# Edge MLP of a four-layer graph network: the gather adds the node rows onto a slot that already holds the edge product

### What does this kernel compute?

```python
def _L1_gnn_ref(x, edge_index, edge_attr, W1, b1, g1, be1, W2, b2, Wu, bu, gu, beu):
    row, col = (edge_index[0], edge_index[1])
    msg_in = jnp.concatenate([x[row], edge_attr], axis=-1)     # 106250 edges, 128 + 32 features
    h = msg_in @ W1 + b1                                       # 256 hidden
    h = jax.nn.gelu(_layernorm(h, g1, be1), approximate=False)
    msg = h @ W2 + b2
    agg = jax.ops.segment_sum(msg, col, num_segments=x.shape[0])
    u = jnp.concatenate([x, agg], axis=-1) @ Wu + bu
    u = jax.nn.gelu(_layernorm(u, gu, beu), approximate=False)
    return u + x

edge_index = jnp.stack([src, dst])
x = _layernorm(x + _L0_gnn_ref(...))     # graph attention
x = _layernorm(x + _L1_gnn_ref(...))     # edge MLP: the change is here
x = _layernorm(x + _L2_gnn_ref(...))     # relational layer
x = _layernorm(x + _L3_gnn_ref(...))     # graph attention
```

### What does the change do?

TensorE's product of the edge features no longer goes to an addition. ScalarE copies the first half of it into the slot, VectorE the second; the gather waits for both and adds the table's rows to what lies in the slot. The waits for a free slot move from the gather to the two copies. ScalarE's squares wait for the gather instead of the addition, and all stages behind the gather, the load of the one-hot matrices and the node work included, get a lag that is three (AHEAD) greater. Squares do not wait for halves any more. The general path ("slow"), which the input does not take, keeps the addition.

```diff
--- before.py
+++ after.py
@@ -40,6 +40,7 @@
 INDEX_AT = 7
 APART = 5
 WEIGHTS_FIRST = -7
+AHEAD = 3
 ONE, AS = F, F + 1
 TAB = AS + 2 * H
 SUMS = AS + H
@@ -1461,7 +1462,7 @@
 def mlp_pass(net):
 
     nc, sh, a = net.nc, net.sh, net.ins
-    names = ["always", "weights_in", "onehot", "summed", "added", "edge_product", "pre", "deviation",
+    names = ["always", "weights_in", "onehot", "summed", "added", "edge_product", "act_filled", "dve_filled", "pre", "deviation",
              "scaled", "hidden", "w1e_zero", "unit_in", "w2_turned", "w2_copied", "w2u", "w2u_ready",
              "x_turned", "xt_ready", "node_product", "variance", "rooted", "factors", "inner_normed", "node_scaled", "activated", "normed", "index_in", "pool_passed", "sp_passed", "dve_passed", "act_passed", "pe_passed"]
     with phase(net, names, ["gathered"], RING, ["operands_in", "hot_in"], HALF) as s:
@@ -1534,7 +1535,7 @@
             pieces = [(load_unit_weights, WEIGHTS_FIRST)]
 
             def fast():
-                drive(sh, [(load, 0), (load_hot, 0)], pieces)
+                drive(sh, [(load, 0), (load_hot, AHEAD + 1)], pieces)
 
             def slow():
                 slow_visits(sp, sh, load_slow, None)
@@ -1544,11 +1545,12 @@
         @s.block.gpsimd
         def _(pool):
             def gather(n):
-                wait(pool, s.summed, n - RING + 1)
+                pool.wait_ge(s.act_filled, n + 1)
+                pool.wait_ge(s.dve_filled, n + 1)
                 for t in range(T):
                     pool.indirect_dma_start(
                         out=rows[:, n % RING, t, :], out_offset=None, in_=net.mlp_table[:, :],
-                        in_offset=bass.IndirectOffsetOnAxis(ap=net.src_i[:, n, t:t + 1], axis=0),
+                        in_offset=bass.IndirectOffsetOnAxis(ap=net.src_i[:, n, t:t + 1], axis=0), compute_op=ALU.add,
                     ).then_inc(s.gathered[n % RING], 16)
 
             def gather_slow(g):
@@ -1583,9 +1585,10 @@
                 dve.drain()
                 nc.vector.tensor_tensor(rows[:, slot, :, :], rows[:, slot, :, :], over_tiles(p_affine[:, 1, :], T, HID), ALU.add).then_inc(s.scaled, 1)
 
-            def pre(n):
-                dve.wait_ge(s.gathered[n % RING], (n // RING + 1) * 16 * T)
-                add_product(n % RING, 2 * n)
+            def fill(n):
+                dve.wait_ge(s.edge_product, 2 * n + 2)
+                wait(dve, s.summed, n - RING + 1)
+                nc.vector.tensor_copy(rows[:, n % RING, T // 2:T, :], p_pre[1][:, :, :]).then_inc(s.dve_filled, 1)
 
             def scale(n):
                 dve.wait_ge(s.deviation, n + 1)
@@ -1664,7 +1667,7 @@
                 refine(nc, scales[:, unit.u % 2, :], shifts[:, unit.u % 2, :], work[:, unit.u % 2, :, :], unit.tiles)
                 dve.drain().then_inc(s.factors, 1)
 
-            pieces = [(copy_w2t, WEIGHTS_FIRST + 2), (join, 4), (inner_factors, 6), (node_affine, 7), (residual, 8), (outer_factors, 10)]
+            pieces = [(copy_w2t, WEIGHTS_FIRST + 2), (join, 4 + AHEAD), (inner_factors, 6 + AHEAD), (node_affine, 7 + AHEAD), (residual, 8 + AHEAD), (outer_factors, 10 + AHEAD)]
             nc.vector.memset(eps[:, :], EPS)
             nc.vector.memset(w1e[:, :, :], 0.0)
             dve.drain().then_inc(s.w1e_zero, 1)
@@ -1683,7 +1686,7 @@
             dve.drain().then_inc(s.always, 1)
 
             def fast():
-                drive(sh, [(pre, 0), (add, 3), (scale, 1)], pieces)
+                drive(sh, [(fill, 0), (add, 3 + AHEAD), (scale, 1 + AHEAD)], pieces)
 
             def slow():
                 slow_visits(dve, sh, slow_group, slow_window)
@@ -1692,24 +1695,29 @@
 
         @s.block.scalar
         def _(act):
-            def squares(slot, done):
+            def squares(slot):
                 for t in range(T):
-                    if t % (T // 2) == 0:
-                        act.wait_ge(s.pre, done + t // (T // 2) + 1)
                     nc.scalar.activation(junk[:, t, :], rows[:, slot, t, :], ACT.Square, accum_out=stats[:, slot, 0, t:t + 1])
                 act.drain()
                 nc.scalar.activation(stats[:, slot, 0, :], stats[:, slot, 0, :], ACT.Sqrt, scale=1.0 / HID, bias=eps[:, 0:1]).then_inc(s.deviation, 1)
 
             def square(n):
                 wait(act, s.scaled, n - RING + 1)
-                squares(n % RING, 2 * n)
+                act.wait_ge(s.gathered[n % RING], (n // RING + 1) * 16 * T)
+                squares(n % RING)
+
+            def fill(n):
+                act.wait_ge(s.edge_product, 2 * n + 1)
+                wait(act, s.summed, n - RING + 1)
+                nc.scalar.copy(rows[:, n % RING, 0:T // 2, :], p_pre[0][:, :, :]).then_inc(s.act_filled, 1)
 
             def gelu(n):
                 act.wait_ge(s.scaled, n + 1)
                 nc.scalar.activation(rows[:, n % RING, :, :], rows[:, n % RING, :, :], ACT.Gelu).then_inc(s.hidden, 1)
 
             def slow_group(g):
-                squares(0, 2 * g)
+                act.wait_ge(s.pre, 2 * g + 2)
+                squares(0)
                 act.wait_ge(s.scaled, g + 1)
                 act.sem_inc(s.act_passed, 1)
                 nc.scalar.activation(rows[:, 0, :, :], rows[:, 0, :, :], ACT.Gelu).then_inc(s.hidden, 1)
@@ -1746,8 +1754,9 @@
                 end.then_inc(s.normed, 1)
 
             def fast():
-                weave(sh, [(inner_normalise, 7, True), (outer_normalise, 11, True), (square, 0, False), (inner_root, 5, True), (outer_root, 9, True),
-                           (gelu, 1, False), (node_gelu, 8, True), (copy_x, 2, True)])
+                weave(sh, [(fill, 0, False), (inner_normalise, 7 + AHEAD, True), (outer_normalise, 11 + AHEAD, True), (square, AHEAD, False),
+                           (inner_root, 5 + AHEAD, True), (outer_root, 9 + AHEAD, True),
+                           (gelu, 1 + AHEAD, False), (node_gelu, 8 + AHEAD, True), (copy_x, 2 + AHEAD, True)])
 
             def slow():
                 slow_visits(act, sh, slow_group, None)
@@ -1764,9 +1773,10 @@
             def edges(n):
 
                 pe.wait_ge(s.operands_in[n % HALF], (n // HALF + 1) * 16)
-                for half in range(2):
-                    wait(pe, s.pre, 2 * n - 1 + half)
-                    products(n % HALF, half)
+                wait(pe, s.act_filled, n)
+                products(n % HALF, 0)
+                wait(pe, s.dve_filled, n)
+                products(n % HALF, 1)
 
             def add_up(n):
                 k, half = n % 2, n % HALF
@@ -1810,7 +1820,7 @@
                 end.then_inc(s.node_product, 1)
 
             def pieces(fast):
-                return [(make_w2u, WEIGHTS_FIRST + 2), (turn_x, 2), (lambda unit: multiply(unit, fast), 4)]
+                return [(make_w2u, WEIGHTS_FIRST + 2), (turn_x, 2 + AHEAD), (lambda unit: multiply(unit, fast), 4 + AHEAD)]
 
             def slow_group(g):
                 pe.wait_ge(s.index_in, (g + 1) * 48)
@@ -1827,7 +1837,7 @@
                 end.then_inc(s.summed, 1)
 
             def fast():
-                drive(sh, [(edges, 0), (add_up, 2)], pieces(True))
+                drive(sh, [(edges, 0), (add_up, 2 + AHEAD)], pieces(True))
 
             def slow():
                 slow_visits(pe, sh, slow_group, slow_window)
```

### Where does the old version spend its time?

The page is one execution under the profiler, slowest core; times in us unless marked ns, Lnnn a source line. Parts: engine busy times, 40 slices in busy tenths (PEclk is TensorE's granted clock), DMA queues, the critical chain, the costliest instruction groups (busy, mean ns, idle before and its releaser), DMA issues. The chain is left out here.

```text
span 4577.4 us, 52500 instructions
## 1 busy us (share of the span) xinstructions
PE 3031.1 (66%) x15416; PEld 2726.3 (60%) x15416; DVE 2524.6 (55%) x5402; ACT 1291.0 (28%) x3452; POOL 3176.3 (69%) x3346
## 2 busy tenths in 40 slices
PE   5777777775778778878683444444444777777775
PEld 4766766664677677767542343434343667666675
DVE  4555555554888888888672121121123555655655
ACT  0001101101787787878650000000000111111111
POOL 5777777775777777777016777777774777777775
PEclk7666666666999999899796566666666666666655
DMA  7555555554555555555152222222223444444442
GB/s 186 163 169 169 169 168 167 168 172 125 166 169 162 169 168 163 169 163 159 39 203 78 55 56 58 55 56 58 55 56 82 113 110 116 111 110 117 110 116 64
DMA packets 284252, 567.56 MB, mean 124 GB/s; under 512 B 108713, under 2 KB 157099, under 8 KB 283947
## 3 DMA queue, kind: packets, MB, share of 16 engines
q0 software_dynamic: 119808, 280.51, 24.3%
q1 hardware_dynamic: 157082, 278.92, 17.9%
q10 hardware_dynamic: 7056, 4.56, 0.4%
HBM read 466.16 MB, written 97.56 MB: 123 GB/s over the span
## 5 line engine op out<-in xcount | busy, mean ns | idle before, releaser
L837 POOL DMA_INDIRECT rows<-gat_table,src_i x1664 | 1571.4, 944 | 522.9 <-issue 521.4
L1549 POOL DMA_INDIRECT rows<-mlp_table,src_i x832 | 790.4, 950 | 304.1 <-issue 289.0
L1251 POOL DMA_INDIRECT rows<-rel_table,rel_i x832 | 785.1, 944 | 308.5 <-issue 308.5
L1118 PE MATMUL p_adc<-adw,hot_t 128*128 128x8 f32 x3328 | 648.0, 332 | 503.3 <-DVE hot_t L877 502.3
L1118 PEld LDWEIGHTS p_adc<-adw,hot_t 128*128 128x128 f32 x3328 | 632.9, 292 | 567.0 <-DVE hot_t L877 565.5
L1408 PE MATMUL p_sum<-hot,rows 128*128 128x128 f32 x1664 | 381.7, 422 | 615.5 <-issue 589.7
L1126 PE MATMUL p_sum<-rows,hot 128*128 128x133 f32 x3328 | 759.0, 416 | 12.1 <-DVE rows L903 12.0
L1408 PEld LDWEIGHTS p_sum<-hot,rows 128*128 128x128 f32 x1664 | 356.9, 326 | 640.7 <-issue 640.7
L1126 PEld LDWEIGHTS p_sum<-rows,hot 128*128 128x128 f32 x3328 | 713.2, 318 | 14.2 <-DVE rows L903 14.2
L1778 PE MATMUL p_sum<-hot,rows 128*128 128x128 f32 x3328 | 462.5, 306 | 218.3 <-ACT rows L1709 218.3
L1778 PEld LDWEIGHTS p_sum<-hot,rows 128*128 128x128 f32 x3328 | 448.2, 219 | 249.1 <-ACT rows L1709 247.5
(11 more groups left out here) (244 smaller groups left out, 3284.9 us busy)
## 6 DMA issues: line engine op xcount, KB each, us to landing
drow<-in_dst_rows SPq DMA_DIRECT2D x208, 512.0 KB
hot_table<-hot SPq DMA_DIRECT2D x104, 512.0 KB, 2.9
hot<-hot_table SPq DMA_DIRECT2D x104, 512.0 KB, 3.8
rows<-gat_table,src_i POOLq DMA_INDIRECT x1664
rel_table<-tab SPq DMA_DIRECT2D x49, 512.0 KB, 2.6
rows<-mlp_table,src_i POOLq DMA_INDIRECT x832, 2.8
eat<-in_edge_t SPq DMA_DIRECT2D x104, 128.0 KB
rows<-rel_table,rel_i POOLq DMA_INDIRECT x832, 2.5
```

The costliest lines, as they stand in the source:

```text
L837: pool.indirect_dma_start(out=rows[:, n % RING, t, :], out_offset=None, in_=net.gat_table[:, :], in_offset=bass.IndirectOffsetOnAxis(ap=ne ...
L1118: end = nc.tensor.matmul(p_adc[k][:, t, 0:2 * H], hot_t[:, k, t * P:(t + 1) * P], adw[:, half, :], start=True, stop=True)
L1251: pool.indirect_dma_start(out=rows[:, n % RING, t, :], out_offset=None, in_=net.rel_table[:, :], in_offset=bass.IndirectOffsetOnAxis(ap=ne ...
L1549: pool.indirect_dma_start(out=rows[:, n % RING, t, :], out_offset=None, in_=net.mlp_table[:, :], in_offset=bass.IndirectOffsetOnAxis(ap=ne ...
```

### How fast was the old version?

| what | before |
|---|---|
| time, median of three | 4584.58 us (4582.7 to 4588.02) |
| time of the profiled execution / its span | 4579.19 us / 4577.4 us |
| PE busy | 3031.1 us (66%) |
| DVE busy | 2524.6 us (55%) |
| ACT busy | 1291.0 us (28%) |
| POOL busy | 3176.3 us (69%) |
| packets of the software DMA queue | 24.3% of 16 engines' span, 280.51 MB |

### What happened to the run time?

The kernel now needs 10.1% more time.

| | before | after |
|---|---|---|
| time, median of eight | 4584.7 us (4582.7 to 4588.73) | 5049.99 us (5048.13 to 5051.51) |
| ratio after / before | | 1.1013, 95% interval 1.1001 to 1.1025 |
| time of the profiled execution / its span | 4579.19 / 4577.4 us | 5049.03 / 5047.3 us |
| PE busy | 3031.1 us (66%) | 3150.2 us (62%) |
| DVE busy | 2524.6 us (55%) | 2406.6 us (48%) |

A forecast was written before the change was run, and what follows sets the result against it. GpSimd's gathers were taken to bound the edge MLP at 1040 us; -55 (work behind the last gather) - 15 (waits) + 17 (later start) gave about -50 us, so 4535 us, range 4515 to 4740.

The forecast's parts named there:

- GpSimd alone sets the pace afterwards: Edge MLP: with VectorE relieved and ScalarE at 8.9 us a group, only GpSimd's 10.0 us a group would set the pace.
- A gather stays at 1.25 us with its gap, 1040 us for all of them: Edge MLP on GpSimd: 950 ns of work plus 0.30 us issue gap per gather, 10.0 us a group, 104 groups.
- The case against: Adding gathers read their destination: issues a quarter longer (200 us), or doubled DMA share sets pace; about 4735 us; slower 0.43.
- The first gather starts 17 us later: Edge MLP start: the first gather can't start at 1126.7 but waits for the first product, losing 17 us.
- The work behind the last gather shrinks by 55 us: Edge MLP end: after the last gather only its own group's work, some 25 us instead of 80, remains.
- Moving half the product to ScalarE and shedding one VectorE operation of 1.2 us gives 50 us: Edge MLP: two VectorE additions become one VectorE copy (1.2 us) and one ScalarE copy (1.0 us); about -50 us in sum.
- the fills run far enough ahead: Edge MLP: with eight slots and later stages three groups behind, copies into slots would be early enough for GpSimd.
- 15 us of waits: Edge MLP: GpSimd's present waits for sums, 15 us, would mostly vanish.

### Why was the prediction wrong?

The prediction was 4535 us with a range up to 4740; the kernel took 5049.99 us, ratio 1.1013 (1.1001 to 1.1025). The main cause: GpSimd sets the pace of the edge MLP before and after, and a gather that adds occupies it for 1.550 us (median) instead of 0.946. 832 x 0.604 = 502 us. In the changed kernel with the addition taken out of the gather and all else left, the time was 4578.3 us; with the addition put into the old kernel's gather, and only the slots zeroed at the start besides (some 17 us), it was 5048.6 us. The rest of the account: GpSimd's waits between the first and the last gather fall from 15.1 to 2.5 us, the first gather starts 19.6 us later after the start of the edge MLP's stage, the work behind the last one is 50.4 us shorter, and the layer ahead takes 9.5 us more.

- **GpSimd alone sets the pace afterwards**: right. After its first gather it waits 2.5 us in all, instead of 15.1 before, and ScalarE waits 570.9 us for gathers.
- **A gather stays at 1.25 us with its gap, 1040 us for all of them**: the step that failed, and it carries the whole outcome. A gather with its gap took 1.86 us, and from the first to the last they took 1545.8 us. No row had shown an adding gather; the sum took it as a plain one, and a higher price stood only in the case against.
- **The case against, an issue longer by a quarter (0.24 us each, 200 us) or transfers that set the pace, 4735 us**: the first half has the place right and the size wrong. The measured addition is 0.604 us, 64% of the 0.946 us of work, and so the time lies far above the range's upper end of 4740 us. That the reading of the destination is the reason, as the prediction had it, no run shows. The second half is wrong. The packets of one gather do take twice the time, 15.0 us of one DMA engine instead of 7.2 (estimates: the software queue's share of 16 engines over 600 us, 50.6% for 324 gathers and 35.8% for 479). But the DMA share rose only from 0.54 to 0.65, and in the kernel that adds only half of each row it was 0.44 and the instruction took the same 1550 ns.
- **The first gather starts 17 us later**: right, 19.6 us counted from the stage's start.
- **The work behind the last gather shrinks by 55 us**: right in size in the changed kernel, 50.4 us, but not for the reason given. There GpSimd is so slow that every engine behind it keeps up: in the old kernel with the adding gather, which has neither the fills nor the longer lags, the work behind the last gather was 54.0 us against 52.8, so the fills and lags do not earn it.
- **Moving half the product to ScalarE and shedding one VectorE operation of 1.2 us gives 50 us**: wrong in size even with a plain gather, 7.5 us (ratio 0.9983, 0.9973 to 0.9993). The operations have the forecast sizes, 1.22 and 1.00 us, and ScalarE's load is near the forecast one (187.3 us busy of 210, or 9.0 us a group). What failed is "the fills run far enough ahead": after the first gather GpSimd waits 29.6 us for the fills, where the sum had its 15 us of waits mostly vanish, and 43.9 us lie between the last gather and the last sum instead of 25. That the fills are late because they wait in order behind old groups and node work is read from the trace of one such wait; no run changed that order.

What goes on inside GpSimd in the added 0.6 us stays open. It does not go by bytes (half the bytes, same time). The queue records 144 packets for an adding gather and 48 for a plain one. The number of packets alone does not settle it: the plain gathers of the relational layer, with 32 packets, take 944 ns, and those of the edge MLP, with 48, take 946. No run changed the number of rows. The Trainium skill, "DMA: Bandwidth & Descriptors", section "Anatomy of one DMA — SWDGE (gpsimd) path", calls the generation of descriptors small and variable against a fixed cost of about 2 us that is mostly the receipt of the write. In this kernel the gathers overlap: where the trace gives the landing of an adding one, it comes 3.0 to 4.8 us after the issue, while the next gather starts after 1.86 us. So that receipt is hidden, and the time on GpSimd itself is what counts: 0.946 or 1.550 us an instruction, by measurement, with the gap of 0.30 us, is the stage's pace.

### What carries over to other kernels?

An addition folded into a gather is not free where the engine that issues the gathers sets the pace: price it on that engine, by one run of the old kernel with only the gather's form changed, before rebuilding a pipeline around it. Moving work off the second-busiest engine pays only as far as the order of work on the others lets it, here 7.5 us of some 50 hoped for; a fill placed ahead of a gather still stands in its engine's order behind older work. To tell the cost of issuing from the cost of moving, halve the bytes and keep the rows: if the instruction's duration stays while the DMA share falls, the bytes are not the cause. A look at the first instruction behind a long pause then tells whether a full queue is.

### What did the runs show of the hardware?

The plain gathers of the layer ahead of the edge MLP are slower in every kernel whose edge MLP holds an adding gather, though their code is the same and they run before any addition. By source line, before and after:

```profile
L837 POOL DMA_INDIRECT rows<-gat_table,src_i x832: 940/944/1100, 50.8 to 1088.4; - x167
```

```profile
L838 POOL DMA_INDIRECT rows<-gat_table,src_i x832: 951/956/1102, 51.1 to 1098.4; - x167
```

944 against 956 ns, 832 times, is 10 us, and the stage starts 9.5 us later. The median in that layer was 955 ns where half of the edge MLP's gathers add, 958 ns where they add half rows and also 958 ns in the old kernel plus the adding gather; with the changed kernel and a plain gather it was 944 ns as before, and the stage started at 1126.4 us. Why a plain instruction should know of a later one is not settled; no run was made for it. In the last layer, which runs after the additions, the medians were 944 ns before and 945 after, but 952 ns where half of the gathers add.
